# Moving the last three tiles of down products of batch 2 into the last batch's attention and middle

**Trace summary.** How to read it: one execution, slowest core, us unless ns; L and a number is a source line. 1 busy time by engine, 2 the same in 40 slices (tenths; PEclk the granted TensorE clock), 3 DMA queues, 4 the chain that set the end, 5 groups by cost and what they waited for, 6 DMA issues and landing times.

```text
span 878.5 us, 17661 instructions
## 1 busy us (share of the span) xinstructions
PE 697.3 (79%) x7005; PEld 505.5 (58%) x7021; DVE 521.6 (59%) x1244; ACT 345.5 (39%) x797; POOL 138.2 (16%) x250
## 2 busy tenths in 40 slices
PE   6648986388899878878999787787998788875597
PEld 6326763235676656635776566645776476453276
DVE  0453435565635498775544598766545898653566
ACT  0223223335533335435533435345543351454331
POOL 5130014200102042000102132000112230001100
PEclk9956976559999889969998889969999899798799
DMA  9820004100000500000000000000000000000000
GB/s 171 148 42 1 1 1 74 24 2 1 2 1 1 98 1 1 10 4 3 1 1 1 2 1 1 13 2 1 1 3 1 1 1 13 1 2 1 1 1 13
DMA packets 23849, 14.36 MB, mean 16 GB/s; under 512 B 14426, under 2 KB 23642, under 8 KB 23770
## 3 DMA queue, kind: packets, MB, share of 16 engines
q1 hardware_dynamic: 16426, 10.86, 6.8%
q10 hardware_dynamic: 7344, 2.39, 1.8%
HBM read 12.16 MB, written 1.09 MB: 15 GB/s over the span
## 4 chain that ended last, share of the span: by engine, by line
PE 53%; DVE 20%; ACT 14%; issue 6%; ACTq 4%; POOL 2%; POOLq 0%; DVEq 0%
PE bank L670 7%; ACT pt L935 7%; PE bank L778 7%; PE bank L723 5%; PE bank L684 4%; PE bank L705 4%; DVE hid L1447 4%; PE bank L541 3%; PE bank L652 3%; PE bank L760 3%; PE bank L761 2%; ACTq L837 2%; PE bank L658 2%; PE bank L653 2%; DVE gsum L1437 2%
## 5 line engine op out<-in xcount | busy, mean ns | idle before, releaser
L1287 DVE TENSOR_REDUCE pmax<-bank 128x1 f32<-128x512 f32 (+14 forms) x288 | 152.8, 538 | 111.9 <-PE bank L687 58.9
L935 ACT ACTIVATE pt<-bank 128x512 f32<-128x512 f32 (+4 forms) x328 | 141.3, 462 | 104.8 <-PE bank L658 30.0
L760 PE MATMUL bank<-ht_m,wt_hi 128*128 128x384 bf16 (+3 forms) x264 | 88.5, 342 | 32.9 <-DVE hid L1447 32.2
L778 PE MATMUL bank<-w2s,hid 128*128 128x128 f32 (+4 forms) x792 | 105.1, 277 | 0.4 <-DVE hid L1447 0.4
L778 PEld LDWEIGHTS bank<-w2s,hid 128*128 128x128 f32 (+2 forms) x792 | 100.6, 189 | 5.5 <-DVE hid L1447 0.9
L968 ACT ACTIVATE silu<-bank 128x384 f32<-128x384 f32 (+2 forms) x132 | 59.6, 464 | 100.0 <-PE bank L761 98.3
L670 PE MATMUL bank<-v,pt 128*128 128x65 f32 (+3 forms) x648 | 90.0, 284 | 5.8 <-ACT pt L935 5.8
L684 PE MATMUL bank<-fk,fq 128*32 128x352 bf16 (+6 forms) x232 | 86.8, 378 | 9.0 <-DVE pmax L1287 7.9
L670 PEld LDWEIGHTS bank<-v,pt 128*128 128x128 f32 (+3 forms) x648 | 79.7, 189 | 15.3 <-issue 5.0
L705 PE MATMUL bank<-fqm,fk 128*128 128x128 bf16 (+1 forms) x720 | 69.8, 214 | 22.9 <-ACT pt L935 20.8
L761 PE MATMUL bank<-ht_m,wt_lo 128*128 128x384 bf16 (+3 forms) x264 | 87.1, 337 | 0.0
(11 more groups left out here) (223 smaller groups left out, 1244.6 us busy)
## 6 DMA issues: line engine op xcount, KB each, us to landing
xs<-in_x SPq DMA_DIRECT2D x8, 1024.0 KB, 11.6
hid<-in_w ACTq DMA_DIRECT2D x4, 320.0 KB
out_dram<-res SPq DMA_DIRECT2D x4, 192.0 KB, 2.3
pt<-bias_ext SPq DMA_DIRECT2D x1, 576.0 KB, 7.6
pt<-in_w ACTq DMA_DIRECT2D x1, 340.0 KB, 12.7
hid<-in_tok_w SPq DMA_DIRECT2D x1, 288.0 KB
out_dram<-res SPq DMA_DIRECT2D x4, 64.0 KB, 1.7
const<-in_const ACTq DMA_DIRECT2D x1, 212.5 KB, 2.9
```

The costliest lines, as they stand in the source:

```text
L760: nc.tensor.matmul(dst, wt(wt_hi, first + c, r), ht_m[:, a:z], start=True, stop=False)
L778: last = nc.tensor.matmul(dst[0:w, C * e0:C * (e0 + ne)], hid[0:r, t % 2, c, q0:q0 + w], w2s[0:r, C * blk:C * (blk + ne)], start=(c == 0), ...
L935: nc.scalar.activation(pt[0:kw, g % PT_RING, 0:m * w], bank[2 + g % 2][0:kw, 0:m * w], ACT.Exp, scale=scale_).then_inc(s_exp, 1)
L1287: nc.vector.tensor_reduce(parts[:, n:n + 1], bank[g % 2][0:w, 0:cols[1] - cols[0]], AX.X, ALU.max).then_inc(s_red, 1)
```

**Timings so far.**

| what | before |
|---|---|
| median of 3 runs | 880.62 us |
| lowest, highest | 879.77, 883.86 us |
| time of the profiled execution | 880.39 us |
| span of the profiled execution | 878.5 us |
| TensorE (PE) busy | 697.3 us, 79% |
| VectorE (DVE) busy | 521.6 us, 59% |
| ScalarE (ACT) busy | 345.5 us, 39% |
| GpSimd (POOL) busy | 138.2 us, 16% |

**Task.**

```python
h = _L0_tok_ref(x, L0_tok_W)
h = jnp.concatenate([h, txt], axis=1)
h = h + _L0_attn_ref(_layernorm(h, axis=-1), ...)     # first attention
h = h + _L0_ffn_ref(_layernorm(h, axis=-1), ...)      # second attention, experts

# end of _L0_ffn_ref
x = x + y @ wo.T                                      # y: second attention
flat = _rmsnorm(x, ln2_w).reshape(-1, Cx)
...                                                   # router: weights of the top 2
for e in range(NE):
    hh = jax.nn.silu(flat @ w1[e].T) * (flat @ w3[e].T)
    out = out + weights[:, e:e + 1] * (hh @ w2[e].T)
return x + out.reshape(Bx, Tx, Cx)
```

**Modification.** Batch 2's eleven `MOE_END` steps leave the place behind its experts. The first five are spread evenly over the 157 steps of batch 3's second attention, and the other six are placed in its middle: one ahead of `turn4`, one ahead of `wo`, two ahead of `rmsa`, two ahead of `rmsb`. All three tiles use bank 5, and each waits for the gate of the tile before it. `base` gets three more tiles, so that tiles 6 to 8 of even and odd batches lie apart, and it is summed in two operations; the wait for the output's transfer moves from GpSimd's sum to VectorE's first gate. `dft` moves into `hid`'s memory. The order of all else is as before.

```diff
+LATE_A2, LATE_Y = 5, [1, 2, 3, 3, 4, 4]
+LATE = [B - 2]
+def late_tile(b, i):
+    return i >= 2 * CHUNK_TILES and b in LATE
+def down_bank(b, i):
+    return 4 + i % 2 if not late_tile(b, i) else 5 if b == B - 2 else 4
...
+def expert(b, *sides):
+    return place(of_pass(b, MOE if b in LATE else MOE + MOE_END), *((of_pass(b, s), at) for s, at in sides))
...
-ORDER += of_pass(B - 2, A12_END + place(MOE + MOE_END, (X_END + HEADS, X_AT)))
-ORDER += of_pass(B - 1, A2 + Y_MID + MOE + MOE_END)
+ORDER += middle(B - 2, (Y_MID, MID_AT)) + expert(B - 2, (X_END + HEADS, X_AT))
+ORDER += spread(of_pass(B - 1, A2), of_pass(B - 2, MOE_END[:LATE_A2])) + place(of_pass(B - 1, Y_MID), (of_pass(B - 2, MOE_END[LATE_A2:]), LATE_Y))
+ORDER += of_pass(B - 1, MOE + MOE_END)
...
+                        if b >= 1:
+                            pe.wait_ge(s_res, NT * b)
...
-                    w, dst, r = tokens(i), bank[4 + i % 2], rows_of(c)
+                    w, dst, r = tokens(i), bank[down_bank(b, i)], rows_of(c)
...
-                        if i >= 2:
+                        if late_tile(b, i):
+                            pe.wait_ge(s_res, NT * b + i)
+                            if down_bank(b, i) == 4:
+                                pe.wait_ge(s_ao2, NT * (b + 2))
+                            else:
+                                pe.wait_ge(s_ao1, NT * (b + 2))
+                        elif i >= 2:
                             pe.wait_ge(s_res, NT * b + i - 1)
...
-                    if b >= 1:
-                        pool.wait_ge(s_out, 48 * b)
-
-                    nc.gpsimd.tensor_tensor(base[:, :, :], h1[:, :, :], x1[:, :, :], ALU.add).then_inc(s_base, 1)
+                    for lo_, hi_ in ((0, 2 * CHUNK_TILES), (2 * CHUNK_TILES, NT)):
+                        to = base_tile(b, lo_)
+                        last = nc.gpsimd.tensor_tensor(base[:, to:to + hi_ - lo_, :], h1[:, lo_:hi_, :], x1[:, lo_:hi_, :], ALU.add)
+                    last.then_inc(s_base, 1)
```

More of the change, by code:

```diff
@@ L206 @@
 START_AT = [5, 7, 8, 10, 12, 13, 15, 16, 16, 16, 16, 16, 16]
-A12_END = A12[:LAST_A2] + place(A12[LAST_A2:], (Y_MID, MID_AT))
-A12_TOK = A12[:LAST_A2] + place(A12[LAST_A2:], (Y_MID, MID_AT), (TOK_X, TOK_AT))
 SETUP = {"fold", "wa", "wt", "w2blocks", "rel", "relq", "w2"}
@@ L217, in of_pass, with middle @@
     return [[(e[0], 0 if e[0] in SETUP else b + SHIFT.get(e[0], 0)) + e[1:] for e in s] for s in steps]
+LATE_A2, LATE_Y = 5, [1, 2, 3, 3, 4, 4]
+LATE = [B - 2]
+DOWN_AT = [5, 8, 11, 15, 19, 22, 26, 30, 33, 38, 42]
+def late_tile(b, i):
+    return i >= 2 * CHUNK_TILES and b in LATE
+def down_bank(b, i):
+    return 4 + i % 2 if not late_tile(b, i) else 5 if b == B - 2 else 4
+def middle(b, *sides):
+    tail = of_pass(b, A12[LAST_A2:])
+    late = ((of_pass(b - 1, MOE_END), DOWN_AT),) if b - 1 in LATE else ()
+    return of_pass(b, A12[:LAST_A2]) + place(tail, *((of_pass(b, s), at) for s, at in sides), *late)
+def expert(b, *sides):
+    return place(of_pass(b, MOE if b in LATE else MOE + MOE_END), *((of_pass(b, s), at) for s, at in sides))
 ORDER = of_pass(-2, [[("fold", 0)]] + TOK_X + place(TOK_HEAD + TOK_TAIL, (WEIGHTS, WEIGHTS_AT)))
@@ L222 @@
 for _b in range(B - 2):
-    ORDER += of_pass(_b, A12_TOK + place(MOE + MOE_END, (X_END + HEADS, X_AT), (TOK_HEAD + TOK_TAIL, NEXT_AT)))
-ORDER += of_pass(B - 2, A12_END + place(MOE + MOE_END, (X_END + HEADS, X_AT)))
-ORDER += of_pass(B - 1, A2 + Y_MID + MOE + MOE_END)
+    ORDER += middle(_b, (Y_MID, MID_AT), (TOK_X, TOK_AT)) + expert(_b, (X_END + HEADS, X_AT), (TOK_HEAD + TOK_TAIL, NEXT_AT))
+ORDER += middle(B - 2, (Y_MID, MID_AT)) + expert(B - 2, (X_END + HEADS, X_AT))
+ORDER += spread(of_pass(B - 1, A2), of_pass(B - 2, MOE_END[:LATE_A2])) + place(of_pass(B - 1, Y_MID), (of_pass(B - 2, MOE_END[LATE_A2:]), LATE_Y))
+ORDER += of_pass(B - 1, MOE + MOE_END)
 class Plan:
@@ L266, in __init__ @@
                     up_in[2 * pair(i * NC + s[3]) + k] = nu
+            if kind == "up" and i == 2 and s[3] == NC - 1:
+                down_in[4], down_in[5] = NT * b + 2 * CHUNK_TILES - 1, NT * b + 2 * CHUNK_TILES
             if kind == "down" and (i + 1) % NC == 0:
-                down_in[4 + (2 * CHUNK_TILES + i // NC) % 2] = NT * b + 2 * CHUNK_TILES + i // NC + 1
+                tile = 2 * CHUNK_TILES + i // NC
+                down_in[down_bank(b, tile)] = NT * b + tile + 1
             if kind in self.JOBS:
@@ L309, in program @@
         scale = sb("scale", [P, 1])
-        dft = sb("dft", [2 * NFREQ, PATCH])
         w_tok = sb("w_tok", [P, HALF, 2, C])
@@ L335, in program @@
         xt, ao_x = qkv[:, :, 0:C], qkv[:, :, C:2 * C]
-        h1, xl, x1, base, res = (sb(n, [P, NT, C]) for n in ("h1", "xl", "x1", "base", "res"))
+        h1, xl, x1, res = (sb(n, [P, NT, C]) for n in ("h1", "xl", "x1", "res"))
+        base = sb("base", [P, NT + CHUNK_TILES, C])
         stat_y = sb("stat_y", [P, 8, NT])
@@ L368, in program @@
         nat = hidf[:, C * C:C * C + NWT * P].rearrange("p (k c) -> p k c", k=NWT)
+        dft = hidf[0:2 * NFREQ, C * C + NWT * P:C * C + NWT * P + PATCH]
         ptf = pt[:, :, :].rearrange("p a b -> p (a b)")
@@ L435, in program, with base_tile @@
         plan = Plan(ORDER)
+        def base_tile(b, i):
+            return i if i < 2 * CHUNK_TILES else i + CHUNK_TILES * (b % 2)
         def taken(eng, name, b, k):
@@ L1434, in gate_tile @@
                     link(nc.vector.tensor_tensor(gated[0:w, :].rearrange("p (e c) -> p e c", c=C),
-                                                 bank[4 + i % 2][0:w, :].rearrange("p (e c) -> p e c", c=C),
+                                                 bank[down_bank(b, i)][0:w, :].rearrange("p (e c) -> p e c", c=C),
                                                  per_token(gate_w[0:w, i, :], C), ALU.mult))
@@ L1439, in gate_tile @@
                         dve.wait_ge(s_base, b + 1)
-                    nc.vector.tensor_tensor(res[0:w, i, :], gsum[0:w, :], base[0:w, i, :], ALU.add).then_inc(s_res, 1)
+                        if b >= 1:
+                            dve.wait_ge(s_out, 48 * b)
+                    nc.vector.tensor_tensor(res[0:w, i, :], gsum[0:w, :], base[0:w, base_tile(b, i), :], ALU.add).then_inc(s_res, 1)
                 def up(b, t, c):
```

**Outcome.** About level: a run takes 0.34% more time than it did.

The changed kernel took 882.38 us (median of 20 runs, 880.96 to 887.21); the kernel before took 879.62 us over its own 20 runs (877.60 to 883.86). The ratio is 1.0034 with a 95% interval of 1.0025 to 1.0044: the change costs 0.34%, about 3 us. The profiled execution of the changed kernel took 881.65 us, its span is 879.7 us.

A forecast was written before the change was run, and what follows sets the result against it. The prediction took fk's copying to bound the last attention's start; -6.0 (earlier start) + 2.3 (attention) + 2.5 (middle) - 0.8 (clock) = -2.0 us, so 878.6 us, range 875.2 to 881.8.

The forecast's parts named there:

- The earlier start: Hand-over to batch 3's second attention: 33 products and three gates removed, fk's copying then holds the first scores; about 6.0 us earlier.
- The cost in the attention: Batch 3's second attention: 15 products in five groups of about 0.66 us and one 1.9 us gate; plus 2.3 us.
- The cost in the middle: Batch 3's middle: tiles 7 and 8's gates and half-clock products delay the norm's multiplication 2.5 to 4.7 us; plus 2.5 us.
- The clock's gain of 0.8 us: First up products after the middle: a busier TensorE may get its clock back sooner; minus 0.8 us.
- The sentence on the other side: Attention's start and middle: half-clock products, every group on the path, both gates delaying fully; 5 and 5 us against 6, 884 us.

**Why the prediction was wrong.**

The forecast was 878.6 us, 2.0 us less than before, in a range of 875.2 to 881.8; measured were 882.38 us, about 3 us more.

- **The earlier start was right.** It forecast that the first maximum of the last attention comes 6.0 us earlier, bound by the copies of fk. It comes 5.7 us earlier.
- **The cost in the attention is the step that failed.** It priced the moved work there, five groups of three products at 0.66 us and a gate of 1.9 us, and counted two thirds of it: 2.3 us. (Two thirds of all that is 3.5 us; 2.3 us is about two thirds of the products alone. With 3.5 us the same sum gives 879.8 us, still below the measured time.) The attention grew by 6.4 us, from 64.8 to 71.2 us. The sum spread the cost evenly and overlooked an order. The first three groups, nine products, cost 0.2 us together, measured to the sixth row maximum of the attention, against a kernel with all products at their old place. The fourth cost 5.6 us, most of it because the groups of three products don't end where a tile ends: its third product is the first of tile 7, which shares tile 6's bank, so TensorE waited 2.09 us for a gate in the middle of the attention, with the attention's own scores queued behind, and ran at half clock for some 10 us. Moving that one product to the next group, with all the work kept, made the attention 3.6 us shorter and took the kernel from a ratio of 1.0034 to 0.999. The shared bank was named in the prediction, but only for the middle.
- **Of the rest of the attention's growth**, 2.8 us, some 2.3 us lie at the same fourth group: its two products, the gate on VectorE and 3.5 us of half clock, not parted by any run. With all but one of each tile's eleven products left out and the gates cut to a small copy and sum, 1.3 to 1.4 us of growth stayed, 1.0 us of it at this place, where TensorE still waited 0.58 us for the small gate. That the counted 2.3 us come near the 2.8 us is chance: the three groups that it priced like the others cost next to nothing.
- **The cost in the middle had the right mechanism, too small a size.** It forecast that both gates stand ahead of steps that the chain needs, that tile 8's products run at half clock, and that the multiplication of the norm comes 2.5 to 4.7 us late; it counted 2.5 us. From the projection's sum the multiplication began 4.2 us later (817.29 less 808.41 is 8.88 us, against 4.72 us), got 1.2 us back by running alone (0.74 us instead of 1.95), and the projection's sum itself came 0.6 us later, behind three products that took 1.65 us at half clock. In sum 3.6 us. Putting tile 7's gate behind the mean square and tile 8's behind the multiplication, in the same bank, made the middle 3.1 us shorter and the ratio 0.9999.
- **The clock's gain of 0.8 us did not come.** The middle's window shows 0.50 with 11 of 19 us busy, and the first up products began at half clock (0.53 us each) as before. With tile 8's products later in the middle, close to them, they began at full clock (0.33 us each), and batch 3's experts took 54.04 instead of 54.40 us. The Trainium skill, "TensorE: Matmul & The Clock Gate", Part 1, says that the array runs at either 1.2 or 2.4 GHz by how busy TensorE has been of late. The trace agrees on the two levels: granted clocks of 0.50 and 1.00, and the same score product at 0.53 and 0.33 us.
- **A term was missing altogether.** The sum took the side edits (everything in the diff but the products' new place) as nothing. With the products put back and these edits kept the kernel took 877.16 us, a ratio of 0.9965. The split of `base` into two sums, one line on GpSimd, made the kernel before 0.29% faster by itself (877.21 us). The gain of the side edits, about 3 us, worked against the move's loss of about 6 us and hid half of it.
- **The sentence on the other side came near.** It gave 884 us for 5 us coming back in each of the two stages. It was 6.4 and 3.6 us against 5.7 us, and the side edits took part of it off. Its mechanism was another, though: not every group lay on the path, and one wait made most of the attention's loss.

The main cause of the measured outcome: the moved products are placed so that TensorE and the chain on VectorE wait for gates, once in the attention (3.6 us, by cutting the group at the tile) and once in the middle (3.1 us, by moving the gates behind the mean square and the norm's multiplication). With both put right the kernel took 875.20 us against 880.15 us for the kernel before on the same chip, 0.52% less, with all 33 products still moved; with neither, it gave away the 5.7 us of the earlier start and more. The side edits alone are at 0.9965, so that the move in itself, once repaired, is worth anything is not shown (0.9948, intervals 0.9933 to 0.9964 and 0.995 to 0.9981).

**What to carry to other kernels.**

Filler work has two costs, its own time and the waits that it brings into an in-order queue: where it fell into gaps the first was nearly nothing here (nine products for 0.2 us), and the second was nearly everything. It is found by walking the groups one by one and asking at each what the first instruction waits for, above all where a group crosses from one buffer's use to the next. Cut groups at those borders, so that the wait falls at the start of a group long after its cause, and put the consumer of filler work on the other engine into a gap that waits for a third engine, not ahead of it. Test a change's side edits alone: here they moved the time as much as the change did, the other way.

**What was not expected of the hardware.**

VectorE's multiplication of 128x576 took 0.74 us with GpSimd idle, 1.95 us beside one GpSimd sum of 128x576, and 1.54 us beside the same sum as two operations of 128x384 and 128x192. GpSimd's operations, timeline of the kernel before and then of the changed kernel, where the multiplication came only after them:

```profile
814.61 1.40 POOL L1116 TENSOR_TENSOR base<-h,x 128x576 f32<-128x576 f32 x1
```

```profile
814.21 1.54 POOL L1158 TENSOR_TENSOR base<-h,x 128x384 f32<-128x384 f32 x2
```

The two operations one by one, in the kernel before with nothing changed but that split, where the multiplication ran beside them (by shape: count, busy us, mean ns):

```profile
L1117 POOL TENSOR_TENSOR base<-h,x 128x192 f32<-128x192 f32 x1 | 1.1, 1108 | 0.0
L1117 POOL TENSOR_TENSOR base<-h,x 128x384 f32<-128x384 f32 x1 | 1.0, 992 | 0.0
```

and in the changed kernel, where they ran alone:

```profile
L1158 POOL TENSOR_TENSOR base<-h,x 128x384 f32<-128x384 f32 x1 | 1.0, 992 | 0.0
L1158 POOL TENSOR_TENSOR base<-h,x 128x192 f32<-128x192 f32 x1 | 0.6, 589 | 0.0
```

Three overlaps agree. Beside the one sum the multiplication began when the sum had 1.33 us to run, and was 1.21 us longer; beside the first of two it began with 0.92 us to run (811.51 plus 0.99, less 811.58), and was 0.80 us longer; and a sum of 128x64 with two SBUF inputs, in the kernel with nearly all moved work left out, began with 1.26 us of a GpSimd operation to run and took 1.34 us instead of 0.23, 1.11 us longer. Each time VectorE lost what the running GpSimd operation had left, less 0.12 to 0.15 us: as far as GpSimd's spans, which are rough, can tell, it reads as if VectorE were held until that operation ended and went ahead of the next. The next was held in turn: the GpSimd sum of 128x192 took 1.11 us beside the multiplication and 0.59 us alone. A reduction of VectorE with one SBUF input was not held: 1.03 us from 809.98 in the changed kernel, beside a GpSimd operation that ran from 809.36 to 810.77, and 1.04 us as the median of its line.

The Trainium skill, "GPSIMD Engine Reference", section 1 (Specifications), says that GpSimd shares its SBUF interfaces with VectorE and that VectorE instructions with two SBUF inputs meet contention. The trace agrees: the multiplication has two inputs in SBUF and takes 0.74 us alone and 1.95 us beside a GpSimd sum.
